# Dense work in three places of the pass, keys sent ahead of the values, and GpSimd sums the small upper blocks

## What was changed

The first norm's steps sit later among the score units. The first dense layer's first half sits between the stages, its second half, the second dense layer's second half and the second norm sit among the value units. The denominator's product over the tokens, its reciprocal and the scaling of the attention output move from the end of the value stage to the first units of the next pass's score stage. The step called up10 now waits until the exponent of the negated maxima is written, since its result goes to `red`. Keys, values, queries and the masked term have buffers of their own; `diag` (three quarters filled with halves) becomes `kd` and `vd`, each filled by 16 transfers. The projections come after value units 12, 14 and 16 in the order keys, queries, values. The residual is loaded by a transfer and not copied from the input. GpSimd sums the upper blocks' pieces of up to 64 columns too. The layer's weights are stored once for each pass.

```diff
@@ -389,25 +386,33 @@
                 for off, n, rs in pieces(j, nj)]
         NMAX = len(MAXP)
         MAX_STEPS = NMAX + 4
-        LOWP = [p for p in MAXP if p[1] < GAP[1]]
-        HIGHP = [p for p in MAXP if p[1] >= GAP[1]]
-        SPREAD_AFTER = 0
-        PE_SLOT = {1: ["project0"], 3: ["mean0"], 5: ["var0"], 9: ["up00"], 11: ["up01"], 12: ["down0"], 13: ["up10"],
-                   14: ["up11"]}
-        DVE_SLOT = {1: ["add_att"], 3: ["centre0"], 5: ["norm0"], 12: ["add_ffn0"]}
-        ACT_SLOT = {3: ["square0"], 5: ["log0", "rstd0"], 6: ["affine0"], 9: ["gelu00"], 11: ["gelu01"],
-                    13: ["gelu10"], 14: ["gelu11"]}
+        UPPER = sum(p[1] >= GAP[1] for p in MAXP)
+        SMALL = 64
+        LOWP = [p for p in MAXP if p[1] < GAP[1] or p[3] <= SMALL]
+        HIGHP = [p for p in MAXP if p[1] >= GAP[1] and p[3] > SMALL]
+        LOW_READ, HIGH_READ = ([sum(q <= u for q, *_ in part) if any(q == u for q, *_ in part) else 0
+                                for u in range(SUNITS)] for part in (LOWP, HIGHP))
+        DEN_AFTER, SPREAD_AFTER = 0, 2
+        REC_AFTER, NORM_ATT_AFTER = 0, 2
+        PE_SLOT = {4: ["project0"], 6: ["mean0"], 8: ["var0"]}
+        DVE_SLOT = {4: ["add_att"], 6: ["centre0"], 8: ["norm0"]}
+        ACT_SLOT = {6: ["square0"], 8: ["log0", "rstd0"], 9: ["affine0"]}
         MASK_AFTER = 13
-        RSTD_AFTER, NORM_AFTER, AFFINE_AFTER, RES_AFTER = 5, 7, 7, 8
-        K_AFTER, QV_AFTER, KEV_AFTER = 8, 14, 12
+        PE_EXP_SLOT = {1: ["up10"], 3: ["up11"], 5: ["down1"], 7: ["mean2"], 9: ["var2"]}
+        ACT_EXP_SLOT = {3: ["gelu10"], 6: ["gelu11"], 11: ["square2"], 13: ["log2", "rstd2"], 16: ["affine2"]}
+        DVE_EXP_SLOT = {1: ["add_ffn0"], 8: ["add_ffn1"], 11: ["centre2"], 15: ["norm2"]}
+        ETOK_AFTER, KEV_AFTER = 2, 17
+        K_AFTER, Q_AFTER, V_AFTER = 12, 14, 16
         NORM_BANKS = {0: acc, 2: ring[:, 1, :]}
+        UP_BANKS = (acc, red)
+        DOWN_BANKS = (ring[:, 1, 0:HALF], ring[:, 1, HALF:UNIT])
         WIDE_BANKS = (ring[:, 0, :], ring[:, 1, :], acc[:], red[:])
         HALVES = [(b, t) for b in range(BATCH) for t in range(2)]
@@ -436,45 +441,55 @@
...
-                    sp.wait_ge(s_full, ONE + it * SUNITS + SUNITS)
-                    load_values(1, s_vx1)
-                    sp.wait_ge(s_lout, ONE + it * ITER_LN + PRE_LN)
-                    sp.dma_start(wb_s[:], wb[bass.ds(l, 1)].rearrange("a p n -> p (a n)")).then_inc(s_wb, 16)
+            def load_input(i, ahead=0):
+                it = i + ahead
+                sp.wait_ge(s_hst, ONE + it * 16 + 16)
+                sp.sem_inc(s_past, 1)
+                sp.dma_start(wa_s[:], wa[ahead:][bass.ds(i, 1)].rearrange("a p n -> p (a n)")).then_inc(s_wa, 16)
+                sp.dma_start(h_in[:], h_dram[ahead:][bass.ds(i, 1)].rearrange("a p n -> p (a n)")).then_inc(s_h, 16)
+            def load_tail(it):
+                sp.wait_ge(s_lnorm, it * ITER_LN + PRE_LN)
+                sp.sem_inc(s_past, 1)
+                sp.dma_start(res[:], h_dram[bass.ds(it, 1)].rearrange("a p n -> p (a n)")).then_inc(s_res, 16)
+                sp.wait_ge(s_lout, ONE + it * ITER_LN + PRE_LN)
+                sp.sem_inc(s_past, 1)
+                sp.dma_start(wb_s[:], wb[bass.ds(it, 1)].rearrange("a p n -> p (a n)")).then_inc(s_wb, 16)
+            def load_attention(it):
+                sp.wait_ge(s_kev, it + 1)
+                sp.sem_inc(s_past, 1)
+                sp.wait_ge(s_full, ONE + it * SUNITS)
+                for h in range(HEADS):
+                    p = slice(h * HD, (h + 1) * HD)
+                    sp.dma_start(kd[p, h % 4 * LO:(h % 4 + 1) * LO, :],
+                                 keys[p].rearrange("p (l j) -> p l j", l=LO)).then_inc(s_kx, 16)
+                sp.wait_ge(s_vev, ONE + it + 1)
+                sp.sem_inc(s_past, 1)
+                sp.dma_start(v_dram, vt).then_inc(s_vst, 16)
+                sp.wait_ge(s_pv, ONE + it)
+                sp.sem_inc(s_past, 1)
+                sp.wait_ge(s_vst, it * 16 + 16)
+                for h in range(HEADS):
+                    sp.dma_start(vd[h * LO:(h + 1) * LO, h % 4 * HD:(h % 4 + 1) * HD, :],
+                                 v_dram[h * HD:(h + 1) * HD, :].rearrange("d (l j) -> l d j", l=LO))\
+                        .then_inc(s_vx, 16)
+            load_input(0)
+            sp.wait_ge(s_zero, 2)
+            load_attention(0)
+            with sp.Fori(0, ITERS - 1) as it:
+                sp.wait_ge(s_qev, it + 1)
+                load_input(it, ahead=1)
+                load_tail(it)
+                sp.wait_ge(s_vx, it * 256 + 256)
+                sp.sem_inc(s_past, 1)
+                load_attention(it + 1)
+            load_tail(ITERS - 1)
             sp.wait_ge(s_fin, ONE + 2 * ITERS - 1)
             for b in range(BATCH):
...
+            def den_by_token(i):
+                pe.wait_ge(s_den, i * len(LOWP) + len(LOWP))
+                pe.wait_ge(s_dend, i * (len(HIGHP) + 1) + len(HIGHP) + 1)
+                pe.wait_ge(s_fin, ONE + i * 2 + 1)
+                for c, cols in enumerate(TILE_COLS):
+                    last = mm(acc[:, c * HEADS:(c + 1) * HEADS], q_t[:, cols], sel[:], start=True, stop=True)
+                last.then_inc(s_dtok, 1)
...
+                                    last = mm(view_block(dst[p, c:c + n], rs), kd[p, :, j],
+                                              view_queries(qry[p, :], rs), start=True, stop=True)
+                    last.then_inc(s_full, 1)
                     if with_tail:
+                        if u == DEN_AFTER:
+                            den_by_token(it - 1)
                         if u == SPREAD_AFTER:
                             spread(it - 1)
                         for step in PE_SLOT.get(u, ()):
                             tail(it - 1, step)
+                pe.wait_ge(s_free, ONE + it * SUNITS + SUNITS)
                 if with_tail:
-                    tail(it - 1, "down1")
-                pe.wait_ge(s_free, ONE + it * SUNITS + SUNITS)
+                    tail(it - 1, "up00")
                 pe.wait_ge(s_max, it * MAX_STEPS + MAX_STEPS)
                 for cols in TILE_COLS:
                     last = nc.tensor.transpose(ring[:, 0, cols], q_t[:, cols], ident[:])
                 last.then_inc(s_rtr, 1)
                 if with_tail:
-                    tail(it - 1, "mean2")
-                pe.wait_ge(s_m, it * 4 + 4)
+                    tail(it - 1, "up01")
+                pe.wait_ge(s_m, it * M_STEPS + M_STEPS)
                 for cols in TILE_COLS:
                     last = nc.tensor.transpose(red[:, cols], q_t[:, cols], ident[:])
                 last.then_inc(s_mb, 1)
-                for cols in TILE_COLS:
-                    last = nc.tensor.transpose(ring[:, 0, cols], q_t[:, cols], ident[:])
-                last.then_inc(s_mbe, 1)
                 if with_tail:
-                    tail(it - 1, "var2")
-                pe.wait_ge(s_vx0, it * 256 + 256)
+                    tail(it - 1, "down0")
+                pe.wait_ge(s_vx, it * 256 + 256)
                 for u in range(SUNITS):
                     pe.wait_ge(s_exp, it * SUNITS + u + 1)
                     pe.sem_inc(s_past, 1)
                     for j, col, nj in ORDER[u]:
-                        if j == FIRST_HIGH:
-                            pe.wait_ge(s_vx1, ONE + it * 256 + 256)
-                            pe.sem_inc(s_past, 1)
-                        jh, jr = divmod(j, BLOCKS // 2)
                         for top in (0, 1):
                             for off, n, rs in pieces(j, nj, fixed_top=top):
                                 for p in DIAGONAL:
-                                    last = mm(view_queries(acc[p, :], rs), diag[p, VALS_AT[jh], p, jr],
+                                    last = mm(view_queries(acc[p, :], rs), vd[p, :, j],
                                               view_block(score[p, col + off:col + off + n], rs),
                                               start=(j == 0), stop=(j == LAST_HIGH or (j == LAST_LOW and top == 1)),
                                               skip_group_check=True)
                     if u == SUNITS - 1:
                         last.then_inc(s_pv, 1)
+                    if with_tail:
+                        for step in PE_EXP_SLOT.get(u, ()):
+                            tail(it - 1, step)
                     if with_next and u == K_AFTER:
                         if with_tail:
-                            pe.wait_ge(s_lin, it * ITER_LN)
-                        project(it + 1, "k", ring[:, 0, :])
-                    if with_next and u == QV_AFTER:
+                            pe.wait_ge(s_lnorm, it * ITER_LN + PRE_LN)
+                        project(it + 1, "k", ring[:, 1, :])
+                    if with_next and u == Q_AFTER:
                         pe.wait_ge(s_kev, it + 2)
-                        project(it + 1, "q", ring[:, 0, :])
-                        if with_tail:
```

(155 more changed lines are left out.)

87 lines of the change are left out of this document (30 added, 57 removed).

## The program it belongs to

```python
L, B, S, D, H, HID = 6, 4, 1024, 128, 16, 512     # HD = D // H = 8
smask[i, j] = (i & j) == 0                        # 1024 x 1024, 0 or 1

def layer(h, p):
    q, k, v = (heads(h @ w + b) for w, b in ((wq, bq), (wk, bk), (wv, bv)))
    scores = einsum('bhqd,bhkd->bhqk', q, k) * scale
    scores = scores * smask                       # masked scores are 0, not -inf
    a = softmax(scores, axis=-1)
    att = merge(einsum('bhqk,bhkd->bhqd', a, v)) @ wo + bo
    h = ln(h + att, g1, be1)
    ff = gelu(h @ w1 + b1) @ w2 + b2
    return ln(h + ff, g2, be2)

h = ln(x) * (1 + ca) + sa + pos_encoding
x = x + ga * ln_final(layer applied 6 times to h)
h = ln(x) * (1 + cb) + sb
x = x + gb * moe(h)                               # 16 experts, top 4, plus shared ones
```

## Where the time went without the edit

| what | before |
| --- | --- |
| time, median of 3 runs | 3501.39 us |
| the profiled execution's own time | 3506.08 us |
| span of the profile | 3503.8 us |
| TensorE matmuls, busy | 2985.4 us (85%) |
| VectorE, busy | 2610.4 us (75%) |
| ScalarE, busy | 1681.6 us (48%) |
| GpSimd, busy | 1335.3 us (38%) |
| mean granted TensorE clock | 0.944 of full speed |
| value products, L648 | 921.1 us, 37440 matmuls |
| score products, L606 | 866.4 us, 26688 matmuls |
| first dense layer, L557 | 192.1 us, 384 matmuls, four to a step |
| second dense layer, L563 | 177.6 us, 384 matmuls, eight to a step |
| chain that ended last | PE 68%, DVE 14%, ACT 9%, issue 7% |

### One profiled run, no edit

One profiled execution on the slowest core, in us unless ns is written; L12 is line 12 of the kernel. 1 busy time (PEld: TensorE's weight loads), 2 busy tenths in 40 slices (PEclk: granted clock), 3 DMA queues, 4 the chain that ended last, 5 costly groups with the idle time before them and its releaser, 6 DMA issues.

```text
span 3503.8 us, 155327 instructions
## 1 busy us (share of the span) xinstructions
PE 2985.4 (85%) x67516; PEld 1985.8 (57%) x67516; DVE 2610.4 (75%) x9159; ACT 1681.6 (48%) x1969; POOL 1335.3 (38%) x2047
## 2 busy tenths in 40 slices
PE   4799898889889888889989988888988988865799
PEld 1656656656655665665666666566566666533333
DVE  3878878787887887787777788788788787745444
ACT  3445454464464554545545446455454554635222
POOL 3425434533632542542443453354254244320000
PEclk8899999999999999999999999999999999986899
DMA  2101101110100110110110110011011011020000
GB/s 80 27 19 39 30 18 39 37 32 18 41 29 20 39 30 18 39 30 18 39 32 20 35 40 30 21 40 30 18 39 30 18 39 37 24 74 4 6 9 9
DMA packets 91026, 104.99 MB, mean 30 GB/s; under 512 B 64881, under 2 KB 68209, under 8 KB 90401
## 3 DMA queue, kind: packets, MB, share of 16 engines
q1 hardware_dynamic: 86944, 82.95, 7.9%
q10 hardware_dynamic: 3456, 12.58, 1.3%
HBM read 53.53 MB, written 29.36 MB: 24 GB/s over the span
## 4 chain that ended last, share of the span: by engine, by line
PE 68%; DVE 14%; ACT 9%; issue 7%; DMA 1%; SPq 0%; DVEq 0%; ACTq 0%
PE acc L648 26%; PE ring L606 14%; DVE red L1026 5%; PE acc L557 5%; PE ring L574 4%; ACT score L847 3%; DVE q_t L1026 3%; PE acc L563 3%; PE acc L738 2%; PE ring L727 2%; PE ring L728 2%; PE acc L540 1%; PE red L668 1%; PE ring L503 1%; PE ring L622 1%
## 5 line engine op out<-in xcount | busy, mean ns | idle before, releaser
L648 PE MATMUL acc<-score,diag 32*32 32x128 f32 (+6 forms) x37440 | 921.1, 251 | 212.0 <-issue 210.0
L648 PEld LDWEIGHTS acc<-score,diag 32*32 32x32 f32 x37440 | 810.2, 136 | 374.5 <-issue 341.9
L1026 DVE TENSOR_TENSOR red<-red,score 128x32 f32<-128x32 f32 (+5 forms) x2520 | 759.8, 302 | 275.8 <-ACT score L847 205.8
L606 PE MATMUL ring<-k_t,diag 32*32 32x64 f32 (+5 forms) x26688 | 866.4, 282 | 67.7 <-ACT score L847 58.4
L1264 POOL TENSOR_TENSOR q_t<-q_t,score 128x64 f32<-128x64 f32 (+4 forms) x1728 | 860.4, 498 | 135.5 <-POOL q_t L1264 0.2
L606 PEld LDWEIGHTS ring<-k_t,diag 32*32 32x32 f32 x26688 | 623.8, 135 | 387.4 <-issue 326.2
L1075 DVE TENSOR_TENSOR score<-red,score 128x64 f32<-128x64 f32 (+6 forms) x3312 | 654.9, 271 | 0.8
L847 ACT ACTIVATE score<-ring 128x1024 f32<-128x1024 f32 (+3 forms) x456 | 419.5, 937 | 485.0 <-PE ring L606 484.9
L865 ACT ACTIVATE score<-score 128x1024 f32<-128x1024 f32 (+3 forms) x456 | 422.0, 966 | 90.9 <-DVE score L1075 79.3
L1239 POOL TENSOR_TENSOR n_t<-n_t 128x512 f32<-128x512 f32 x240 | 293.9, 1225 | 406.5 <-DMA v_scratch<-n_t 389.6
L1093 DVE TENSOR_TENSOR red<-red,score 128x64 f32<-128x64 f32 (+5 forms) x1536 | 387.4, 252 | 63.4 <-DVE red L1093 0.5
(11 more groups left out here) (186 smaller groups left out, 2647.4 us busy)
## 6 DMA issues: line engine op xcount, KB each, us to landing
wb_s<-in_wb SPq DMA_DIRECT2D x24, 581.0 KB, 4.7
h_in<-h_scratch SPq DMA_DIRECT2D x24, 512.0 KB, 5.4
diag<-gl SPq DMA_DIRECT2D x768, 16.0 KB
v_scratch<-n_t SPq DMA_DIRECT2D x24, 512.0 KB, 2.7
diag<-v_scratch SPq DMA_DIRECT2D x768, 16.0 KB
h_scratch<-att ACTq DMA_DIRECT2D x24, 512.0 KB, 3.7
wa_s<-in_wa SPq DMA_DIRECT2D x24, 193.5 KB, 4.9
score<-in_x_t SPq DMA_DIRECT2D x8, 512.0 KB, 6.4
```

What stands on the lines that cost most here:

```text
L606: last = mm(view_block(dst[p, c:c + n], rs), diag[p, KEYS_AT[jh], p, jr], view_queries(k_t[p, :], rs), start=True, stop=True)
L648: last = mm(view_queries(acc[p, :], rs), diag[p, VALS_AT[jh], p, jr], view_block(score[p, col + off:col + off + n], rs), start=(j == 0), s ...
L1026: V.tensor_tensor(r, r, s, ALU.max).then_inc(s_max, 1)
```

## Forecast, written ahead of the run

TensorE was taken to bound the loop: scores 55, step between 9 and values 62.6 us make 126.6, plus 2.5 for late keys: 129 against 130.4 us a pass, 34 us won in 24 passes. Forecast 3465 us, range 3385 to 3560.

## On the chip

Run time went down by 0.71%.

The changed kernel takes 3473.41 us (median of 7 runs, 3462.78 to 3481.6) against 3501.17 us before (7 runs beside them). The ratio is 0.9929, 95% interval 0.9911 to 0.9947: 0.7% faster, 28 us or 1.2 us in each of the 24 passes.

What follows compares the result with a forecast made beforehand.

Steps and rivals of the forecast that it cites:

- TensorE bounds the loop, and only idle time can be won: Whole pass: TensorE busy 114.8 of 130.4 us, VectorE 102.5; the change takes little TensorE work away, so only idle time counts.
- A pass of 130.4 us becomes 129 us: Whole pass: stages sum to 126.6 us, plus 2.5 us of waiting for keys; 34 us won over 24 passes.
- The value stage grows from 54.7 to 62.6 us, with 5 us of gaps: Weighted-value stage: 46.0 us of present computing, 11.6 us of work taken in and 5 us of gaps make 62.6 us.
- The score stage falls by 9.6 us to 55: Score stage: products 36.1, dense steps and transposes 8.7, last copy and maxima 6, stalls 4: 55 us against 64.6.
- The late keys cost 2.5 us of waiting: Pass end: key evacuation and loads take 2.1 + 11.1 us and a landing, about 15 us hidden; 2.5 us of waiting added.
- GpSimd's longer sums are hidden by the longer stage: Value stage: GpSimd's sums, 41.4 us, grow by an estimated 12 us, which the longer stage hides.
- Handing sums to GpSimd wins nothing itself: Value stage: giving GpSimd the small upper blocks shortens VectorE's part, but VectorE does not bound that stage, so nothing is won.
- The chances: Whole kernel, against the one before: faster 0.57, same 0.12, slower 0.31.

## Review

### Why the time fell by 0.7%, and by no more

**The main cause of the gain** is that dense work closed the gaps of the value stage. The kernel before left TensorE idle for 7.5 us of a 52.2 us value stage, in gaps most of which stand behind 127 or 128 small matmuls, 7.4 of the 7.5 us in the middle of a unit, where no exponent is awaited. The changed kernel does 11.6 us of dense products there and leaves 1.6 us idle, so the stage grew by only 3.5 us. With nothing changed but 11.6 us of dummy dense products a pass put into the old kernel's value stage, the kernel took 105 us more for 279 us of added work, and the idle time fell to 2.75 us; a higher clock made the other products of that stage 1.9 us shorter. The dummy products thus account for 4.8 of the 6.0 us of filled gaps; the last 1.2 us no run separates (the change also sends far fewer small packets, 9840 under 512 B in place of 64881). The filled gaps are over five times the net gain (1.1 us a pass), since idle time rose elsewhere: by 2.2 us in the score stage and by 3.1 us at the pass end.

**The main cause of its smallness** is that the pass end got two late arrivals. The keys for the next scores come 3.1 us after the last value product, and the denominator's sums, ended by GpSimd 4.0 us after it, hold a product that TensorE has to do behind the first score unit. Sending the keys from two queues alone gave nothing (3475 us). Giving VectorE the 64-column sums back alone gave 3432 us. Both gave 3313 us, 5.1% under the kernel before. The idle wait also cost clock: the ten microseconds behind a 3.3 us standstill had a granted clock of 0.57 (in the mean of the inner passes 0.67, and 1.00 with both edits), and the 512-column score products took 759 ns instead of 632 with both edits, 291.1 against 239.1 us in the whole kernel. Of the 6.8 us a pass that both edits gave, 3.1 were idle time and 3.7 clock.

Point by point:

- *TensorE bounds the loop, and only idle time can be won.* Right for this change: it was busy 2985.4 us and then 2982.9 us, and idle time in a pass fell from 14.8 to 13.8 us. Not right as a rule: with both edits 3.7 of the 6.8 us won in a pass were busy time, since the same products ran at a higher clock.
- *A pass of 130.4 us becomes 129 us.* The difference was right (1.4 forecast, 1.1 measured), the level was not. The stretch I read ran 2.3 us into the next pass, and the mean pass was 126.5 us before and 125.4 after.
- *The value stage grows from 54.7 to 62.6 us, with 5 us of gaps.* Mis-sized: it grew by 3.5 us, to 55.7, with 1.6 us of gaps. I gave the gaps 3.7 us of relief from 11.6 us of dense work, and it took 6.0.
- *The score stage falls by 9.6 us to 55.* Mis-sized the other way: by 5.0 us, to 58.0. The score products themselves went from 36.1 to 38.7 us at the lower clock, and idle time rose from 5.8 to 8.0 us, since waits for the sums (0.8 us) and gaps named issue (1.3 us) now fall there. The denominator's product, which the change moved into this stage, had no term in my sum; it takes 2.8 us there. The value stage came out 4.4 us better than forecast and the score stage 4.6 us worse. That the two cancelled is luck, and the total was right only by it.
- *The late keys cost 2.5 us of waiting.* Near: 3.1 us. But my working, 2.1 + 11.1 us and a landing against 15 us of work that hides them, leaves next to nothing; the 2.5 us were an allowance. In the pass shown, 15.9 us went by from the key projection's end to the first score product, and only 12.6 us of work hid them: five units follow that projection and not six, since a pass has 18 units and not 19. The price in clock, 2.5 us more in a pass for the 512-column products alone (291.1 − 230.4 us, over 24), was not in the sum at all.
- *GpSimd's longer sums are hidden by the longer stage.* Wrong, and the step that mattered most for what was left to win. I added 12 us to a chain that ended 8.2 us before the last value product, and let the stage be 8 us longer. The stage was 3.5 us longer, and the chain, counted from the first value product, grew by 15.7 us (44.0 to 59.7): 11.8 us of adding and the rest waits between. So it ended 4.0 us late.
- *Handing sums to GpSimd wins nothing itself.* Right for this kernel's limit of 64 columns: with VectorE doing all of them the kernel took 3477.66 us, ratio 0.9958, with 64 columns 3473.41, ratio 0.9929, and the intervals overlap. Wrong as a rule: with the keys early, no handing over took 3480, up to 64 columns 3475, up to 32 columns 3313 us. VectorE does bound the pass end when it keeps all of them: its sums ended 4.0 us before the last value product in the kernel before, and 4.4 us after it here, where the dense layer's adds and the norm's centring stand ahead of them in VectorE's order.
- *The chances.* I gave 0.57 to faster and 0.12 to the same, though my own sum was a change of only 1.0%.

What stays open: why the score stage keeps 8.0 us of idle time with both edits. The waits there are for ScalarE's copies behind the first norm, 2.9 us in a pass, and for the last maxima; no run took them away.

### What to carry to other kernels

When moving work makes a bound engine's stage shorter, list everything that has to be ready at its new end and when each arrives; two that come within a microsecond of each other hide each other, and undoing either alone shows almost nothing. Balance shared reductions so that both engines end before the bound one does, and try the limit again after every other change to the stage. A gap of a few microseconds before a stage can be worth more than its length, since the clock behind it was lower here: removing 3.1 us of idle time a pass made the pass 6.8 us shorter.

### What the runs showed of the hardware

- TensorE's gaps named issue, in which it waited for nothing that the profile shows, mostly stand behind 127 or 128 small matmuls with their weight loads, some 256 instructions, or behind a multiple of that: 0.6 to 3.8 us each in the pass read of the kernel before. They shrank or vanished where dense products of 2 us and more stood between. The Trainium skill, page "Runtime: NRT & Kernel Launch", section "Instruction fetch mechanics", says that instructions are refilled in blocks of 256 and that crossing a block is mostly hidden. The trace agrees with the 256. It doesn't on the hiding: 7.5 us in a pass were lost. That the gap is the fetch itself is inferred from this count and from the run with dummy products; no row shows a fetch.
- The clock followed TensorE's idleness at the pass end. With a 3.3 us standstill the next ten microseconds had 0.57, with both waits gone 1.00 (means over the inner passes: 0.67 and 1.00). The Trainium skill, page "TensorE: Matmul & The Clock Gate", section "Part 1: The HAM clock gate", gives 1.2 GHz as the idle state and 2.4 GHz as the busy one. The records here show those two levels, a share of 0.5 or 1.
